# A second break of TensorE, behind the third quarter of Wx Ww

## The chip, the cores and the metric

The kernel runs on all 8 cores of one Trainium2 chip. The metric is the device time of the slowest core in microseconds. Each core has TensorE (matrix products, with its weight loads shown apart), VectorE, ScalarE, GpSimd and SyncE, which issues the DMAs. The cores exchange nothing.

## The reference

```
x = x + 0.5 * ffn(layernorm(x))            # ffn: W2 fwht(silu(W1 x) * (W3 x))
x = x + mixing(layernorm(x) * gamma + beta)
x = x + 0.5 * ffn(layernorm(x))

# in mixing:
w = sigmoid((xn @ Wx) @ Ww + bw)
k, v, r = xn @ Wk, xn @ Wv, sigmoid(xn @ Wr)
state = (1 - w_t) * state + k_t v_t^T;   y_t = r_t state;   out = y @ Wout
```

x is 2 x 1024 x 512, the hidden size is 2048, all in float32. fwht is the Walsh-Hadamard transform along the hidden axis.

## The kernel before, in words

Each core owns 256 tokens and also computes the tokens ahead of them that its mixing needs, so that it starts from 1024 tokens: two chunks of 512. There are three stages: a first feed-forward over all 1024 tokens, the mixing, and a second feed-forward over the 256 own tokens. Large products are done as three passes over split numbers, high by high, high by low and low by high; ScalarE makes a high part and VectorE or GpSimd the low part as a difference.

Two products are moved onto the weights. The Walsh-Hadamard transform is applied to W2, in quarters, during the first feed-forward. And Wx Ww is multiplied out once: this is the first thing that TensorE does, while the tokens are still being loaded and normalised. It is a 512 x 512 x 512 product in plain float32. `small_product(k, ms)` does quarter `k` of its inner dimension for the row blocks `ms`, four of 128x512 into the four `down` banks (line 462); each of these float32 matmuls shows in the profile as two MATMUL and two LDWEIGHTS instructions. The quarters wait for their DMAs, `wx_loaded[k]`.

The order on TensorE is written out by hand, in lines 527 to 548. First the quarters 0, 1 and 2, then the first half of quarter 3 (`small_product(KD - 1, (0, 1))`), the sixteen transposes of the normalised first chunk (line 472), the second half of quarter 3, and then the gate and lin products of the first step (`up`, lines 486 to 488), which wait until all of the transposed input has been split (`xt_ready`).

Behind quarter 0 TensorE has a break: its last matmul signals `rest_wanted`, ScalarE answers with a copy of 512 columns of zeros per partition (from `hid`, cleared by VectorE at the start, into a place of `early` that nothing reads), which signals `rested`, and TensorE waits for that (lines 527 to 531 and 624 to 628). `RESTS` is how many quarters have such a break behind them, `REST_COPIES` how many times 512 columns one copy has. The copy is the first thing in ScalarE's queue. Behind it come, in this order, the high part of the first group's gate weights (`up_high(0, (0,))`, line 567), the high parts of the four transposed tiles (line 189), the high part of the lin weights, and the four copies of Wx Ww out of PSUM (line 635). VectorE clears `hid`, normalises the first chunk, takes the low part of the gate weights (line 696), then the low parts of the transposed tiles (line 196), the last of which lets the gate products begin.

Engines run their queues in order and meet at semaphores. Chunk 1 is transposed after the second step's first gate and lin products.

Of the kernel before, what the change touches and what calls it, by code (L numbers as in the profile page):

```python
# [21 lines left out]
ACT = mybir.ActivationFunctionType  # L22

P = 128
# [8 lines left out]
TC = 512  # L33
# [165 lines left out]
def first_feed_forward(nc, block, signals, sh, x_in, w1g, w3g, w2t, wxt, ww, had_in, ident_in, gamma, beta, bw, w2p, wxw, mix_in, early,  # L199
# [11 lines left out]
    DQ = D // NQ  # L211
    QT = NB // NQ
    UP_ON_DVE = 4
    RESTS = 1
    REST_COPIES = 1
    TRANSFORM_AT = {(3, 0): 0, (5, 0): 1, (6, 1): 2, (7, 1): 3}
    FLY_HI_AT = {(2, 0): 0, (4, 0): 1, (5, 1): 2, (6, 1): 3}
    UPS_HI_AT = {3: 2, 4: 3, 7: 4, 8: 5, 11: 6, 12: 7}
# [3 lines left out]
    with ExitStack() as ctx:  # L222
        def sb(name, shape, dt=F32):
            return ctx.enter_context(nc.sbuf_tensor(f"ffn1_{name}", shape, dt))

        def sem(name):
            return signals.enter_context(nc.semaphore(f"ffn1_{name}"))
# [9 lines left out]
        hid = sb("hid", [P, HT, TC])  # L237
# [12 lines left out]
        def blocks(t):  # L250
            return t.rearrange("p (n d) -> p n d", d=DQ)
# [6 lines left out]
        fly_hi, fly_lo = blocks(eighth(3)), blocks(eighth(4))  # L258
        wx_sb, ww_sb, wxw_sb = (early[:, i, :].rearrange("p (k d) -> p k d", d=D) for i in (5, 6, 7))
        out_stage = blocks(wb1_f32[:, 4:6, :].rearrange("p a c -> p (a c)"))  # L260
        rest_out = early[:, 3:5, :].rearrange("p a (n t) -> p (a n) t", t=TC)[:, 0:REST_COPIES, :]
        slots = [(hid_hi[:, s], hid_lo[:, s]) for s in range(2)]
        slots += [slot_of(eighth(i)) for i in (5, 6, 7)]
        slots += [slot_of(sh.xn_r[:, :, :].rearrange("p n d -> p (n d)"))]
# [10 lines left out]
        rest_source = sem("rest_source")  # L275
        rest_wanted = sem("rest_wanted")
        rested = sem("rested")
# [180 lines left out]
        def _(pe):  # L458
            def small_product(k, ms):
                pe.wait_ge(wx_loaded[k], 32)  # L460
                for m in ms:
                    last = nc.tensor.matmul(down[m][:, :], wx_sb[:, k, m * P:(m + 1) * P], ww_sb[:, k, :],  # L462
                                            start=(k == 0), stop=(k == KD - 1))
                    if k == KD - 1:
                        last.then_inc(wxw_done, 1)
                return last
# [59 lines left out]

            for k in range(KD - 1):
                last = small_product(k, range(KD))
                if k < RESTS:
                    last.then_inc(rest_wanted, 1)  # L530
                    pe.wait_ge(rested, k + 1)
            small_product(KD - 1, (0, 1))
            pe.wait_ge(ident_loaded, 16)
            for j in range(TPC):
# [23 lines left out]
        def _(act):  # L558
            def up_high(g, ms=(0, 1)):
                b = g % 2  # L560
                if g >= 2:

                    last_use = max(n for n in range(STEPS) if SEQ[n][0] == g - 2)
                    act.wait_ge(lin_done, HT * (last_use + 1))
                for m in ms:
                    act.wait_ge(up_loaded[m][b], 16 * (g // 2 + 1))
                    nc.scalar.activation(w_hi[b][m], raw[b][m], ACT.Copy).then_inc(ups_hi, 1)  # L567
# [53 lines left out]
                act.wait_ge(mix_loaded[n], 16)  # L621
                nc.scalar.activation(mix_split[n][0], mix_raw[n], ACT.Copy).then_inc(mix_hi, 1)

            for i in range(RESTS):
                act.wait_ge(rest_source, 1)
                act.wait_ge(rest_wanted, i + 1)
                zeros = hid[:, 0, :].unsqueeze(1).to_broadcast([P, REST_COPIES, TC])
                nc.scalar.activation(rest_out, zeros, ACT.Copy).then_inc(rested, 1)
            up_high(0, (0,))
            for j in range(TPC):  # L630
                transposed_high(nc, act, sh.xt(0), first_bank[j], j, transposed, j + 1).then_inc(xt_hi_ready, 1)
# [1055 lines left out]
def build(nc, x, in_history, w1g, w3g, w2t, wxt, ww, wk, wv, wr, wo, bw, gamma, beta, had, ident, masks, out):  # L1687
    def scratch(name, shape, dt=F32):
        return nc.dram_tensor(name, shape, dt, kind="Internal").ap()
    w2p = scratch("w2p", [NG, P, HT, D])  # L1690
    wxw = scratch("wxw", [P, KD, D])
    wr_v, wk_v, wv_v, wo_v = (w.rearrange("(k p) d -> p k d", p=P) for w in (wr, wk, wv, wo))
    with ExitStack() as ctx:
        sh = Shared(nc, ctx)

        raw_loaded = [[ctx.enter_context(nc.semaphore(f"ffn2_raw{m}_loaded{b}")) for b in range(2)] for m in (1, 3, 2)]
        early = alias(nc, "early", [P, 8, 4 * D], F32)
        mix_w = ctx.enter_context(nc.sbuf_tensor("mix_w", [P, 4, 2, KD, D], F32R))
        mix_split = [[mix_w[:, n, i] for i in range(2)] for n in range(4)]
        block = ctx.enter_context(nc.Block())  # L1700
        ffn1 = first_feed_forward(nc, block, ctx, sh, x, w1g, w3g, w2t, wxt, ww, had, ident, gamma, beta, bw, w2p, wxw,
                           (wr_v, wk_v, wxw, wv_v), early, mix_w, mix_split)
        mix = mixing(nc, block, ctx, sh, ffn1, w1g, w3g, w2p, raw_loaded, wo_v, masks, in_history, mix_split)
        second_feed_forward(nc, block, ctx, sh, mix, w1g, w3g, w2p, raw_loaded, out.rearrange("(n p) d -> p n d", p=P))
# [53 lines left out]
```

## Time and profile before

| | us |
|---|---|
| median of 3 runs | 488.97 (488.93 to 489.12) |
| the profiled execution, device time | 488.78 |
| its span, slowest core (6) | 487.0 |
| spans of the 8 cores | 484.9 to 487.0 |
| TensorE busy in that core | 475.8 (98%) |
| VectorE, ScalarE, GpSimd busy | 290.7, 164.3, 100.0 |
| first matmul, first gate product in that core | starts at 4.50, at 27.31 |

The span runs from the first to the last instruction of a core; the device time has some 1.8 us around it. Times of rows are microseconds from the span's start. PE is TensorE's matmuls, PEld its weight loads, ACT ScalarE, DVE VectorE, POOL GpSimd. Matmuls are pipelined: one has begun before the one ahead of it has ended, and their ends are modelled, so that the distance from start to start says more than one's duration.

### The profile page before, as it was taken

To read this page: it belongs to the slowest core of one execution; us is meant where nothing else is said; L and a number is where in the kernel's file an instruction comes from. 1 tells how busy PE (TensorE), PEld (TensorE's weight loads), DVE (VectorE), ACT (ScalarE), POOL (GpSimd) and SP (SyncE) were. 2 spreads that over 40 slices of the span, in tenths; PEclk is the share of its full clock that TensorE was granted. 3 is DMA by queue.
4 is the path that set the end of the run, shared out by engine and by line. 5 is a ranking of instruction groups with operands and counts; after the bars stand their busy time and mean duration, and the time that the engine had idled before them with its cause. 6 is when DMAs were issued, how large, how long until landed. Compare 5 with 4: busy or idle time off the path is not lost.

```text
span 487.0 us, 6480 instructions; the slowest of 8 cores (484.9 to 487.0 us)
## 1 busy us (share of the span) xinstructions
PE 475.8 (98%) x2566; PEld 399.3 (82%) x2566; DVE 290.7 (60%) x460; ACT 164.3 (34%) x255; POOL 100.0 (21%) x43
## 2 busy tenths in 40 slices
PE   5999999999999999999999999999999999999997
PEld 2478888888888888888888889988898887899996
DVE  2489898887552433443353589976584206586563
ACT  0183354336602230221222412333223122755541
POOL 0000000002710312070325523000000003484640
PEclk9899999999999999999999999999999999999999
DMA  8996035342480112020052021000000023456611
GB/s 229 256 307 212 1 86 151 100 138 66 151 255 4 43 44 86 1 86 1 0 172 88 1 87 59 1 2 0 1 0 1 1 86 128 178 186 205 193 67 43
DMA packets 27437, 45.30 MB, mean 93 GB/s; under 512 B 1552, under 2 KB 16144, under 8 KB 27152
## 3 DMA queue, kind: packets, MB, share of 16 engines
q1 hardware_dynamic: 27408, 44.90, 29.9%
q8 instruction: 20, 0.33, 0.3%
q14 instruction: 9, 0.07, 0.1%
HBM read 39.13 MB, written 5.77 MB: 92 GB/s over the span
## 4 chain that ended last, share of the span: by engine, by line
PE 94%; DVE 3%; ACT 1%; issue 1%; DMA 1%; SPq 0%; DVEq 0%; ACTq 0%
PE mix_pj L1233 9%; PE ffn_gate L486 6%; PE ffn_down L521 6%; PE ffn_lin L486 6%; PE ffn_gate L487 6%; PE ffn_down L523 6%; PE ffn_gate L488 6%; PE ffn_down L522 6%; PE ffn_lin L488 6%; PE ffn_lin L487 6%; PE mix_row L1233 5%; PE ffn_down L462 4%; PE mix_lv L1309 3%; PE ffn_gate L950 2%; PE ffn_lin L950 2%; PE ffn_gate L951 2%
## 5 line engine op out<-in xcount | busy, mean ns | idle before, releaser
L724 DVE TENSOR_TENSOR x<-x,ffn_down 128x512 f32<-128x512 f32 x64 | 43.4, 685 | 28.3 <-PE ffn_down L523 28.3
L705 DVE TENSOR_TENSOR ffn_hid<-ffn_silu,ffn_lin 128x512 f32<-128x512 f32 x32 | 22.0, 686 | 59.9 <-PE ffn_lin L488 53.6
L1233 PE MATMUL mix_pj<-xt,mix_w 128*128 128x256 f32 (+1 forms) x336 | 55.4, 318 | 0.0
L1233 PEld LDWEIGHTS mix_pj<-xt,mix_w 128*128 128x128 f32 x336 | 46.9, 189 | 3.9
L684 DVE TENSOR_TENSOR early<-early 128x1024 f32<-128x1024 f32 x32 | 38.7, 1219 | 0.5
L435 POOL TENSOR_TENSOR wb<-raw,wb 128x1024 fp32r<-128x1024 f32 x4 | 11.1, 2807 | 127.6 <-ACT wb L567 127.6
L587 ACT ACTIVATE ffn_silu<-ffn_gate 128x512 f32<-128x512 f32 x32 | 18.9, 592 | 54.3 <-PE ffn_gate L488 54.3
L1226 POOL TENSOR_TENSOR wb<-raw,wb 128x1024 fp32r<-128x1024 f32 x2 | 4.8, 2395 | 102.8 <-ACT wb L1527 102.8
L462 PE MATMUL ffn_down<-early 128*128 128x512 f32 x32 | 19.0, 755 | 6.6 <-DMA early<-in_ww 4.5
L486 PE MATMUL ffn_gate<-xt,wb 128*128 128x512 f32 x64 | 25.0, 391 | 0.2 <-DVE xt L196 0.2
L486 PE MATMUL ffn_gate<-xt,ffn_wb 128*128 128x512 f32 x64 | 25.0, 390 | 0.0
L487 PE MATMUL ffn_gate<-xt,wb 128*128 128x512 f32 x64 | 24.9, 390 | 0.0
L487 PE MATMUL ffn_gate<-xt,ffn_wb 128*128 128x512 f32 x64 | 24.9, 389 | 0.0
L488 PE MATMUL ffn_gate<-xt,wb 128*128 128x512 f32 x64 | 24.9, 389 | 0.0
L488 PE MATMUL ffn_gate<-xt,ffn_wb 128*128 128x512 f32 x64 | 24.9, 389 | 0.0
L488 PE MATMUL ffn_lin<-xt,ffn_wb 128*128 128x512 f32 x64 | 24.9, 389 | 0.0
L486 PE MATMUL ffn_lin<-xt,wb 128*128 128x512 f32 x64 | 24.9, 389 | 0.0
L487 PE MATMUL ffn_lin<-xt,wb 128*128 128x512 f32 x64 | 24.9, 389 | 0.0
L488 PE MATMUL ffn_lin<-xt,wb 128*128 128x512 f32 x64 | 24.9, 389 | 0.0
L486 PE MATMUL ffn_lin<-xt,ffn_wb 128*128 128x512 f32 x64 | 24.9, 389 | 0.0
L487 PE MATMUL ffn_lin<-xt,ffn_wb 128*128 128x512 f32 x64 | 24.9, 389 | 0.0
L1233 PE MATMUL mix_row<-mix_w,xt 128*128 128x512 f32 x96 | 24.1, 400 | 0.0
(208 smaller groups left out, 1188.5 us busy)
## 6 DMA issues: line engine op xcount, KB each, us to landing
raw<-in_w1g SPq DMA_DIRECT2D x16, 512.0 KB, 5.7
raw<-in_w3g SPq DMA_DIRECT2D x16, 512.0 KB, 6.9
raw<-w2p SPq DMA_DIRECT2D x14, 512.0 KB, 6.3
early<-in_w2t SPq DMA_DIRECT2D x4, 1024.0 KB, 9.6
w2p<-ffn_wb_f SPq DMA_DIRECT2D x8, 384.0 KB, 5.4
early<-in_wxt SPq DMA_DIRECT2D x4, 256.0 KB, 6.7
early<-in_ww SPq DMA_DIRECT2D x4, 256.0 KB, 7.2
x<-in_x SPq DMA_DIRECT2D x4, 256.0 KB, 6.2
```

Of the source, the lines that this page charges most:

```text
L462: last = nc.tensor.matmul(down[m][:, :], wx_sb[:, k, m * P:(m + 1) * P], ww_sb[:, k, :], start=(k == 0), stop=(k == KD - 1))
L486: nc.tensor.matmul(psum[:, :], hi[:, k, cols], xt_hi[c][:, k, :], start=(k == 0), stop=False)
L487: nc.tensor.matmul(psum[:, :], hi[:, k, cols], xt_lo[c][:, k, :], start=False, stop=False)
L488: last = nc.tensor.matmul(psum[:, :], lo[:, k, cols], xt_hi[c][:, k, :], start=False, stop=(k == KD - 1))
L521: nc.tensor.matmul(down[t][:, :], hh[:, h, cols], hi[:, h, :], start=(h == 0), stop=False)
L522: nc.tensor.matmul(down[t][:, :], hh[:, h, cols], lo[:, h, :], start=False, stop=False)
L523: last = nc.tensor.matmul(down[t][:, :], hl[:, h, cols], hi[:, h, :], start=False, stop=(h == HT - 1))
L684: nc.vector.tensor_tensor(dst[:, :, i], src[:, :, 0], src[:, :, 1], (ALU.add, ALU.subtract)[i]).then_inc(flown, 1)
L705: nc.vector.tensor_tensor(hid[:, h, :], silu[:, h, :], lin[h][:, :], ALU.mult).then_inc(hid_done, 1)
L724: nc.vector.tensor_tensor(xt, xt, down[t][:, :], ALU.add).then_inc(added, 1)
L950: nc.tensor.matmul(psum[:, 0:width], hi[:, k, cols], xt_hi[:, k, :], start=(k == 0), stop=False)
L1233: last = nc.tensor.matmul(psum, lhs[a][:, kk, lcols], rhs[e][:, kk, rcols], start=(i == 0), stop=(i == len(steps) - 1))
```

## The change

The two numbers `RESTS` and `REST_COPIES` go; a tuple `REST_BEHIND` names the quarters that have a break behind them, 0 and 2. TensorE signals and waits behind each of them, and ScalarE does two copies of 512 columns, each into a place of its own, in its queue ahead of everything else that it does. Nothing else is changed.

```
-    RESTS = 1
-    REST_COPIES = 1
+    REST_BEHIND = (0, 2)
...
-        rest_out = early[:, 3:5, :].rearrange("p a (n t) -> p (a n) t", t=TC)[:, 0:REST_COPIES, :]
+        rest_out = early[:, 3:5, :].rearrange("p a (n t) -> p (a n) t", t=TC)
...
             for k in range(KD - 1):
                 last = small_product(k, range(KD))
-                if k < RESTS:
+                if k in REST_BEHIND:
                     last.then_inc(rest_wanted, 1)
-                    pe.wait_ge(rested, k + 1)
+                    pe.wait_ge(rested, REST_BEHIND.index(k) + 1)
             small_product(KD - 1, (0, 1))
...
-            for i in range(RESTS):
-                act.wait_ge(rest_source, 1)
+            act.wait_ge(rest_source, 1)
+            for i in range(len(REST_BEHIND)):
                 act.wait_ge(rest_wanted, i + 1)
-                zeros = hid[:, 0, :].unsqueeze(1).to_broadcast([P, REST_COPIES, TC])
-                nc.scalar.activation(rest_out, zeros, ACT.Copy).then_inc(rested, 1)
+                nc.scalar.activation(rest_out[:, i, :], hid[:, 0, :], ACT.Copy).then_inc(rested, 1)
             up_high(0, (0,))
```

## Rows read from the trace of the kernel before

**Rows 1.** The cores: span, mean granted TensorE clock.
```profile
core 0: 484.9 us, clock 1.000
core 2: 485.1 us, clock 1.000
...
core 6: 487.0 us, clock 0.996
```
**Rows 2.** The page, busy time of the engines of core 6 (share, instructions).
```profile
PE 475.8 (98%) x2566; PEld 399.3 (82%) x2566; DVE 290.7 (60%) x460; ACT 164.3 (34%) x255; POOL 100.0 (21%) x43
```
**Rows 3.** Waits of TensorE in core 6: us in total, times, longest.
```profile
PE ffn_down L462 <- DMA early<-in_ww: 4.5, 1, 4.5
PE ffn_down L462 <- ACT early L628: 2.1, 1, 2.1
PE mix_row L1384 <- DVE xn L172: 0.6, 1, 0.6
PE ffn_gate L950 <- DVE xt L196: 0.5, 1, 0.5
```
**Rows 4.** Timeline of core 6: start, duration, engine, line, instruction, idle before it.
```profile
4.50 6.56 PE L462 MATMUL ffn_down<-early 128*128 128x512 f32 x8 [4.50 <-DMA early<-in_ww]
...
11.14 1.28 ACT L628 ACT_TABLE_LOAD   x1 [11.14 <-PE ffn_down L462]
...
12.44 0.63 ACT L628 ACTIVATE early<-ffn_hid 128x512 f32<-128x512 f32 x1
...
13.12 10.55 PE L462 MATMUL ffn_down<-early 128*128 128x512 f32 x20 [2.06 <-ACT early L628]
...
18.75 1.06 ACT L567 ACTIVATE wb<-raw 128x1024 fp32r<-128x1024 f32 x1 [5.69 <-DMA raw<-in_w1g]
...
19.84 1.22 DVE L696 TENSOR_TENSOR wb<-raw,wb 128x1024 fp32r<-128x1024 f32 x1 [3.34 <-ACT wb L567]
...
23.50 1.04 PE L472 MATMUL ffn_gate<-ident,xn 128*128 128x128 f32 x8
...
24.14 1.09 ACT L189 ACTIVATE xt<-ffn_gate 128x512 fp32r<-128x512 f32 x2 [4.33 <-PE ffn_gate L472]
...
24.77 1.29 DVE L196 TENSOR_TENSOR xt<-ffn_gate,xt 128x512 fp32r<-128x512 f32 x2 [3.70 <-ACT xt L189]
...
27.31 0.50 PE L486 MATMUL ffn_gate<-xt,wb 128*128 128x512 f32 x1 [0.18 <-DVE xt L196]
```
**Rows 5.** Timeline of TensorE in core 2.
```profile
12.92 8.85 PE L462 MATMUL ffn_down<-early 128*128 128x512 f32 x20 [2.06 <-ACT early L628]
...
25.42 0.50 PE L486 MATMUL ffn_gate<-xt,wb 128*128 128x512 f32 x1 [0.18 <-DVE xt L196]
```
**Rows 6.** Timeline of TensorE's weight loads in core 2, around the break.
```profile
9.84 0.19 PEld L462 LDWEIGHTS ffn_down<-early 128*128 128x128 f32 x1 [0.24 <-issue]
12.92 0.30 PEld L462 LDWEIGHTS ffn_down<-early 128*128 128x128 f32 x2 [2.89 <-ACT early L628]
13.46 0.19 PEld L462 LDWEIGHTS ffn_down<-early 128*128 128x128 f32 x1 [0.24 <-issue]
13.89 0.19 PEld L462 LDWEIGHTS ffn_down<-early 128*128 128x128 f32 x1 [0.24 <-issue]
```
**Rows 7.** The same in core 6.
```profile
9.78 0.34 PEld L462 LDWEIGHTS ffn_down<-early 128*128 128x128 f32 x1 [0.52 <-issue]
...
13.65 0.29 PEld L462 LDWEIGHTS ffn_down<-early 128*128 128x128 f32 x1 [0.24 <-issue]
```
**Rows 8.** Windows of cores 2, 6, 6: length, busy by engine, PEclk, DMA share, GB/s.
```profile
14.00:20.00 6.00, 6.00 (x16) 2.65 (x15) 3.78 (x9) 1.06 (x1) 0.00 (x0) 1.00 1.01 311
...
14.00:20.00 6.00, 6.00 (x11) 2.38 (x10) 2.55 (x8) 1.06 (x1) 0.00 (x0) 0.74 1.01 321
...
23.10:25.10 2.00, 2.00 (x17) 1.71 (x16) 0.33 (x1) 0.96 (x2) 0.00 (x0) 1.00 1.02 303
```

## The prediction

> **What bounds the kernel now.** First the cores: the profiled execution took 488.78 us outside and 487.0 us as the span of its slowest core, 6; cores 0 and 2 were shorter and are the only ones with a mean granted clock of 1.000 [rows 1]. Then the busy shares: TensorE is busy 98% of the span [rows 2]. The list of waits shows how little it stands idle: 4.5 us for the first weights, 2.1 us for the break that is there already, then 0.6 and 0.5 us far behind [rows 3]. So whatever is put between two TensorE instructions lengthens the run unless a later wait swallows it. The timeline shows the stage of the change [rows 4]: 8 instructions for the first quarter of Wx Ww (each float32 matmul is two of them), an idle stretch from 11.06 to 13.12 us with ScalarE's table load and copy inside it, then 20 more instructions without a gap, of which 16 are the second and third quarters and 4 half of the last, the transposes, the last 4, and at 27.31 us the first gate product, which waits for VectorE's low part of the transposed input.
>
> What comes behind is the same for every core: core 6 has 487.0 - 27.31 = 459.69 us from the first gate product to the end, core 2 has 485.1 - 25.42 = 459.68 [rows 1, 4, 5]. A core that gets there 1.9 us later ends 1.9 us later. That is the view on which most rests: over those two cores nothing in the last 460 us gives a late start back.
>
> **The first break, part by part.** It is the nearest row for the second. In core 6 the matmuls end at 4.50 + 6.56 = 11.06 us; ScalarE's table load begins at 11.14 and takes 1.28, the copy begins at 12.44 and takes 0.63, and TensorE goes on at 13.12 [rows 4]. The idle time is 2.06, and without the table load (with the 0.02 behind it) 0.76 us remain: 0.08 for the signal there, 0.63 copy, 0.05 back.
>
> But idle time is not the whole price, since matmuls overlap. The weight loads of core 2, which was at full clock on both sides of the break, show it [rows 6]. The last weight load ahead of the break begins at 9.84, the first behind it at 12.92 (two are merged in that row), the third at 13.46. Undisturbed ones follow each other at 13.89 - 13.46 = 0.43 us, so the third would have begun at 9.84 + 3 x 0.43 = 11.13. The break cost 13.46 - 11.13 = 2.33 us, 0.27 more than its idle time: the last matmul has to run out and the first weights have to be loaded with nothing beside it. Less the table load, 2.33 - 1.28 = 1.05, and less the 0.02 behind it 1.03; I take 1.04.
>
> **What the change does.** The first break stays as it is: the same semaphores, one copy of 512 columns; the broadcast over one copy was the same 512 columns. Its output lies at the same place. I cost that edit at nothing; the copy is 0.63 us and even a changed form could only move it by part of that.
>
> Added: one signal on the last matmul of the third quarter, one wait on TensorE, one copy 128x512 on ScalarE. In core 6 the third quarter ends four spacings before the end of the 20 instructions, at 13.12 + 10.55 - 4 x 0.43 = 21.95 us. There:
> - TensorE. Queued behind its wait are the first half of the last quarter, the transposes, and all the rest. All of it moves by the price of a break. The input of this half has long landed and ScalarE has nothing in hand, so nothing of the break lies beside other work that TensorE needed.
> - No table load: ScalarE runs the same function at 18.75 behind the first copy with no table load ahead of it [rows 4]. So the price is that of the first break without it, 1.04 us.
> - ScalarE. Its queue is in order, and the second copy stands ahead of the split of the first gate weights. That split now starts at 18.75, waiting for its DMA; it would wait for the break: copy 22.03 to 22.66, split 22.68 to 23.74. ScalarE is next wanted for the transposed input at 24.14 + 1.04 = 25.18 [rows 4]. So 1.4 us of cover remain; if they were gone, the lateness would pass one for one into the path.
> - VectorE. The low part of the same weights waits for that split: now 19.84, afterwards 23.77 to 24.99. VectorE is next wanted at 24.77 + 1.04 = 25.81, so 0.8 us of cover are left [rows 4]. The statistics and the normalised tiles come ahead of it: the 3.34 us of idle time before 19.84 begin at 16.50, long before the break.
> - No DMA, GpSimd or SyncE instruction is moved, and no load waits for a signal that comes early enough to matter: loads in this stretch are issued without waits, until the one for Wx Ww's result.
> - Behind the transposes the order is a closed chain, TensorE, ScalarE, VectorE, TensorE, all of it shifted by 1.04. The wait at 27.31 (0.18 us idle) goes on existing at the new place.
>
> The price from both sides. From below: the copy alone, 0.63. From above: the same count for core 6, whose clock was going up and down around its break: 13.65 - 9.78 - 3 x 0.43 = 2.58, less the table load 1.30 us [rows 7]. The value taken, 1.04, comes from the core that was at full clock, as every core is at 21.95. A gain below nothing is excluded for the break itself, since TensorE has no wait behind it that would be shortened before the first gate product, and only 0.18 us there.
>
> **The clock.** The second thing that a break does in this trace. Behind the first one core 6 was granted 0.74 on average from 14 to 20 us, core 2 was granted 1.00 [rows 8]; the 20 instructions took 10.55 in core 6 and 8.85 in core 2, so a fall to 1.2 GHz costs 1.70 us [rows 4, 5]. Core 6 still loaded weights in 0.34 us at 9.78, the size of the half rate, and had at most just come up to 2.4 GHz when its 2.06 us of idle time began; core 2 loaded them in 0.19 us at 9.84 [rows 6, 7], was up longer, and did not fall. The 0.74 over 6 us is 3.1 us at half rate, so core 6 is at full rate again from about 17.1, and the second break has 0.76 us of idle time behind some 4.8 us of matmuls at full rate. So I expect no fall. The page TensorE: Matmul & The Clock Gate of the Trainium skill, section HAM oscillation, warns of idle gaps, and its Part 4 says that transposes do not count as busy for the clock as matmuls do. By that rule a break 1.7 us ahead of 16 transposes is worse placed than one far from them, and the sum would be that of the first rival below; this trace has the transposes at a granted clock of 1.00 [rows 8], with no break near them.
>
> **Sum.** 487.0 + 1.04 = 488.0 us span, 488.78 + 1.04 = 489.8 us for the profiled execution. The median of the three runs, 488.97, is 0.19 above the profiled one; from it 488.97 + 1.04 = 490.0 us. That is 0.21% slower. A measurement of this kernel tells about 0.2%, 0.98 us, from no change, so the forecast lies right at that line: slower, and perhaps not measurably so.
>
> **The rivals.**
> 1. The clock falls again. Idle time and transposes together leave one core with too little to do, and it runs at 1.2 GHz for as long as behind the first break. Price 1.04 + 1.70: 491.7 us. For it: six of eight cores fell behind the first break, and the slowest core alone sets the time. Against it: 0.76 us idle rather than 2.06, and matmuls at full rate right before and for 1.7 us behind. Chance 0.07.
> 2. The second copy costs what the first did, 2.33 us (a table load again, or something of its size): 491.3 us. Against it stands the ScalarE row at 18.75. Chance 0.02.
> 3. Not slower. The fall behind the first break does not happen in the slowest core. It is worth 1.70, more than the new break costs: 488.97 + 1.04 - 1.70 = 488.3 us. The point from which it decides: all eight cores would have to be at 2.4 GHz well before about 11 us, as cores 0 and 2 were, so that their first break leaves the clock alone. For it: two cores did so, and it hangs on when in a core's life its first matmul falls. Against it: nothing ahead of the first break is changed, and the three runs before lie within 0.19 us, so the slowest core seems to fall in all of them. A part of it, or a slack in the last 460 us that the comparison of cores 2 and 6 does not show, would bring 489.0 or so. Chance of both together 0.08.
>
> **How the numbers follow.** 0.83 for the forecast, 490.0 us. Its bounds are 488.97 + 0.63 = 489.6 and 488.97 + 1.30 = 490.3; with the 0.2 us by which runs differ the range is 489.4 to 490.6. It leaves the rivals out, 0.17 together. Within the forecast I give 0.50 to more than 0.2% slower and 0.33 to within 0.2%. Slower: 0.50 + 0.07 + 0.02 = 0.59. The third rival is 0.05 within 0.2% and 0.03 faster. Same: 0.38. Faster: 0.03.
>
> **What would show it.** In the trace after: a second idle stretch of TensorE of 0.7 to 0.8 us behind the 24th of these instructions, a ScalarE copy of 0.63 us in it with no table load; a distance of the weight loads across it longer by 1.04 than three spacings; the first gate product 1.04 us later in a core whose clock does as before; and 459.7 us from there to the end. It is wrong if the granted clock leaves 1.00 again behind the second break (rival 1), if the span from the first gate product to the end is shorter than 459.7 (slack that I did not see), or if the split of the gate weights or its low part ends behind the first transposed tile, so that the cover of 1.4 or 0.8 us was not there.

## The result, and the profile after

The changed kernel takes 490.05 us (median of all its runs), the kernel before 489.2 in as many. Of the comparable runs the medians are 490.04 and 489.04, the ratio is 1.0017 with a 95% interval of 1.0011 to 1.0023: slower by 0.5 to 1.1 us. (Runs in which one die of the chip ran at a lower clock throughout are left out of ratios, and the cores of such a die out of tables and counts of cores, here and below.) The recorded ratio stands for 0.8 us, the two medians are 1.0 us apart; both lie in the interval. The forecast was 490.0 us.

The cores of the changed kernel, with span and mean granted clock:

```profile
core 1: 484.9 us, clock 1.000
...
core 3: 488.2 us, clock 0.997
core 4: 485.8 us, clock 1.000
```

Cores come in two classes, as in [rows 1]: those whose clock fell behind the first break (0.996 or 0.997) and those in which it did not (1.000). Which core is in which class changes from run to run, and in the comparable runs the slowest core is one of the first class. The timeline of core 3, which fell (start, duration, engine, line, instruction, idle time before it):

```profile
4.53 6.69 PE L461 MATMUL ffn_down<-early 128*128 128x512 f32 x8 [4.53 <-DMA early<-in_ww]
...
13.28 8.83 PE L461 MATMUL ffn_down<-early 128*128 128x512 f32 x16 [2.06 <-ACT early L626]
...
21.09 0.19 PEld L461 LDWEIGHTS ffn_down<-early 128*128 128x128 f32 x1 [0.24 <-issue]
...
22.15 0.63 ACT L626 ACTIVATE early<-ffn_hid 128x512 f32<-128x512 f32 x1 [8.92 <-PE ffn_down L461]
22.68 1.04 ACT L566 ACTIVATE wb<-raw 128x1024 fp32r<-128x1024 f32 x1
...
22.83 1.98 PE L461 MATMUL ffn_down<-early 128*128 128x512 f32 x4 [0.72 <-ACT early L626]
23.37 0.19 PEld L461 LDWEIGHTS ffn_down<-early 128*128 128x128 f32 x1 [0.24 <-issue]
23.76 1.22 DVE L694 TENSOR_TENSOR wb<-raw,wb 128x1024 fp32r<-128x1024 f32 x1 [7.06 <-ACT wb L566]
...
25.29 1.09 ACT L189 ACTIVATE xt<-ffn_gate 128x512 fp32r<-128x512 f32 x2 [1.56 <-PE ffn_gate L471]
...
25.92 1.29 DVE L196 TENSOR_TENSOR xt<-ffn_gate,xt 128x512 fp32r<-128x512 f32 x2 [0.94 <-ACT xt L189]
...
28.46 0.50 PE L485 MATMUL ffn_gate<-xt,wb 128*128 128x512 f32 x1 [0.18 <-DVE xt L196]
```

The 20 instructions of [rows 4] have become 16 and 4 with 0.72 us of idle time between them; the copy takes 0.63 and has no table load ahead of it. From the last weight load ahead of the break to the third behind it there are 23.37 - 21.09 = 2.28 us; three spacings of 0.43 are 1.29, so the break costs 0.99. From the first instruction behind the first break to the first gate product it is 28.46 - 13.28 = 15.18 us, against 27.31 - 13.12 = 14.19 in core 6 of before [rows 4]: again 0.99. And 488.2 - 28.46 = 459.74 us are left to the end, against 459.69. The idle times of ScalarE and VectorE ahead of the transposed input, 1.56 and 0.94 us, are the cover that the delayed split of the gate weights still had.

The granted clock of core 3 (length, busy time of the five engines, PEclk, DMA share, GB/s):

```profile
14.00:20.00 6.00, 6.00 (x11) 2.50 (x11) 2.55 (x8) 0.00 (x0) 0.00 (x0) 0.72 1.03 330
20.00:24.00 4.00, 3.28 (x8) 1.25 (x7) 0.24 (x1) 1.57 (x2) 0.00 (x0) 1.00 1.01 265
24.00:28.00 4.00, 4.00 (x22) 2.46 (x20) 3.06 (x5) 2.71 (x5) 0.00 (x0) 1.00 0.75 252
```

The fall behind the first break is as in [rows 8]; over the second break and the transposes the clock is 1.00.

### The profile page after: what moved, and what is told of

The parts are those of the page before. It is cut to its first block, busy times and chain, and to the rows that moved or that the text cites. A ratio compares the mean times of both kernels' runs of the same rounds, so it can differ in the third digit from the quotient of the medians.

```text
span 488.2 us, 6482 instructions; the slowest of 8 cores (484.9 to 488.2 us)
## 1 busy us (share of the span) xinstructions
PE 476.3 (98%) x2566; PEld 399.3 (82%) x2566; DVE 290.9 (60%) x460; ACT 164.9 (34%) x256; POOL 99.9 (20%) x43
## 4 chain that ended last, share of the span: by engine, by line
PE 94%; DVE 3%; ACT 1%; issue 1%; DMA 1%; SPq 0%; DVEq 0%; ACTq 0%
PE mix_pj L1231 9%; PE ffn_gate L485 6%; PE ffn_down L520 6%; PE ffn_gate L487 6%; PE ffn_down L522 6%; PE ffn_lin L487 6%; PE ffn_down L521 6%; PE ffn_lin L486 6%; PE ffn_gate L486 6%; PE ffn_lin L485 6%; PE mix_row L1231 5%; PE ffn_down L461 4%; PE mix_lv L1307 3%; PE ffn_gate L948 2%; PE ffn_lin L948 2%; PE ffn_gate L949 2%
```

## Where the 0.99 us goes: the cores by class

The median spans over 29 runs of the kernel before, from the group of the last experiments, and the 44 of the changed kernel (in brackets the number of cores):

| kernel | fell once (0.996, 0.997) | did not fall (1.000) |
|---|---|---|
| before | 486.8 (122) | 484.65 (110) |
| changed | 487.8 (149) | 485.3 (171) |

The cores that fell pay all of it, 1.0 us. Those that did not pay 0.65 us; the rest is swallowed. In the kernel before, an early core can stand idle for the transposes of the second chunk. Core 0 did, whose first gate product began at 24.34 us:

```profile
PE ffn_down L472 <- DVE xn L172: 0.6, 1, 0.6
```

In the profiled run of the changed kernel no core waits there, and its earliest first gate product begins at 25.13 us. The experiments below show this wait at work. Since the slowest core is one that fell, it does not show in the time.

In a later group the changed kernel was run eight times more. One run was comparable, 490.53 us; its median spans over all these runs are 487.75 (18 cores that fell) and 485.15 (10 that did not), as in the table.

**Which cores fall.** The eight instructions of the first quarter tell it. They begin at 1.2 GHz (weight loads of 0.34 us, of 0.19 once the clock is up [rows 6, 7]), and the earlier it comes up, the shorter they are. In the six profiled kernels with the long first break (before, changed, and four of the experiments below) they took 5.08 to 5.88 us in the 24 cores that did not fall behind it, and 6.00 to 6.69 us in the 24 that fell. So behind the first break, of 2.06 us, it is the cores whose clock came up late that fall, as the prediction read it from cores 2 and 6. The experiments show that this holds for that break alone.

## Experiments: the length and the place of the second break

**Its length.** Three edits of the second copy, 1, 1024 and 2048 columns instead of 512; the first copy stays at 512:

```
-                nc.scalar.activation(rest_out[:, i, :], hid[:, 0, :], ACT.Copy).then_inc(rested, 1)
+                cols = (TC, 1)[i]                       # 1 column
+                nc.scalar.activation(rest_out[:, i, 0:cols], hid[:, 0, 0:cols], ACT.Copy).then_inc(rested, 1)
...
+                n = (1, 2)[i]                           # (1, 4)[i] for 2048
+                zeros = hid[:, 0, :].unsqueeze(1).to_broadcast([P, n, TC])
+                nc.scalar.activation(rest_out[:, i:i + n, :], zeros, ACT.Copy).then_inc(rested, 1)
```

> The changed kernel with a second copy of 1 column instead of 512. ScalarE's copies take 0.63 us for 512 columns and 0.36 for 128, so one column should take about 0.27. Theory (of the 0.98 us of the second break only the copy goes with its length; the signals and the lost overlap stay): idle 0.36 instead of 0.72, price on the weight loads 0.98 - 0.36 = 0.62 us, ratio to the kernel before 1.0010 to 1.0013. Rival (most of the price is the copy): price below 0.4 us. The granted clock as in the changed kernel, 1.00 behind 18 us.

> The changed kernel with a second copy of 1024 instead of 512 columns (the first unchanged). ScalarE takes 0.43 us more for 1024 columns than for 512 (1.06 against 0.63). Theory (the break is paid in full): first gate product 0.43 us later than in the changed kernel for the same clock, ratio to it 1.0009. Rival (from some length on the clock falls to 0.50 behind it): granted clock below 1.00 for some microseconds behind 22 us and 1.7 us more.

> The changed kernel with a second copy of 2048 columns, which makes that break as long as the first with its table load: copy 0.63 + 3 x 0.43 = 1.92 us, idle about 2.01, price 2.27 us. Theory of the prediction (the clock falls when an idle time like the first comes soon after it came up; behind seven microseconds at full rate it does not): no fall behind the second break, first gate product 1.29 us later than in the changed kernel for the same first half, time 491.3 us. Rival (two microseconds of idle time shortly ahead of the transposes let the clock fall to 0.50 in some cores wherever they stand, as they did in a kernel with only this break, though on a die that was at 0.81 as well): 1.7 us more in these cores, time 493.0 us.

Measured: 489.53 us, 1.0012 (1.0003 to 1.0020), for one column, 490.5 us, 1.0027 (1.0016 to 1.0039), for 1024, 491.11 us, 1.0055 (1.0036 to 1.0075), for 2048; medians of comparable runs, ratios to the kernel before. Copy and weight loads around the break, with 1 column, in core 0:

```profile
20.63 0.19 PEld L461 LDWEIGHTS ffn_down<-early 128*128 128x128 f32 x1 [0.24 <-issue]
21.94 0.30 PEld L461 LDWEIGHTS ffn_down<-early 128*128 128x128 f32 x2 [1.12 <-ACT early L627]
22.48 0.19 PEld L461 LDWEIGHTS ffn_down<-early 128*128 128x128 f32 x1 [0.24 <-issue]
...
21.68 0.20 ACT L627 ACTIVATE early<-ffn_hid 128x1 f32<-128x1 f32 x1 [8.92 <-PE ffn_down L461]
```

with 1024 columns, in core 1:

```profile
20.71 0.19 PEld L461 LDWEIGHTS ffn_down<-early 128*128 128x128 f32 x1 [0.24 <-issue]
...
23.41 0.19 PEld L461 LDWEIGHTS ffn_down<-early 128*128 128x128 f32 x1 [0.24 <-issue]
...
21.77 1.06 ACT L628 ACTIVATE early<-ffn_hid 128x1024 f32<-128x1024 f32 x1 [8.92 <-PE ffn_down L461]
```

and with 2048, in core 0:

```profile
20.46 0.19 PEld L461 LDWEIGHTS ffn_down<-early 128*128 128x128 f32 x1 [0.24 <-issue]
...
24.02 0.19 PEld L461 LDWEIGHTS ffn_down<-early 128*128 128x128 f32 x1 [0.24 <-issue]
...
21.52 1.91 ACT L628 ACTIVATE early<-ffn_hid 128x2048 f32<-128x2048 f32 x1 [8.92 <-PE ffn_down L461]
```

Each distance less 1.29 is the price of the break:

| columns | copy | price | price less copy |
|---|---|---|---|
| 1 | 0.20 | 0.56 | 0.36 |
| 512 (changed kernel) | 0.63 | 0.99 | 0.36 |
| 1024 | 1.06 | 1.41 | 0.35 |
| 2048 | 1.91 | 2.27 | 0.36 |

The price is the copy plus 0.36 us, whatever the copy. I had taken one column for 0.27; it takes 0.20, and the break came out at 0.56 instead of 0.62. The rival for it, a price below 0.4, is out. The copy is still the larger part, 0.63 of 0.99; of the 0.36, 0.09 are idle time beside the copy (0.72 - 0.63) and 0.27 the overlap lost at both ends of the break.

**The clock behind a long second break.** At 2048 columns it is idle for 2.00 us, as the first is with its table load for 2.06. Three cores, 0, 5 and 7, fell behind the first break only. The other five had not fallen there, and fell behind the second. TensorE of core 1, then of core 0:

```profile
4.46 5.76 PE L461 MATMUL ffn_down<-early 128*128 128x512 f32 x8 [4.46 <-DMA early<-in_ww]
12.28 7.13 PE L461 MATMUL ffn_down<-early 128*128 128x512 f32 x16 [2.06 <-ACT early L628]
21.41 2.95 PE L461 MATMUL ffn_down<-early 128*128 128x512 f32 x4 [2.00 <-ACT early L628]
...
20.00:24.00 4.00, 2.58 (x4) 1.05 (x5) 1.23 (x1) 2.31 (x2) 0.00 (x0) 0.79 1.05 306
24.00:28.00 4.00, 4.00 (x21) 3.08 (x19) 2.07 (x4) 2.60 (x5) 0.00 (x0) 0.79 0.99 297
```

```profile
4.25 6.34 PE L461 MATMUL ffn_down<-early 128*128 128x512 f32 x8 [4.25 <-DMA early<-in_ww]
12.65 8.83 PE L461 MATMUL ffn_down<-early 128*128 128x512 f32 x16 [2.06 <-ACT early L628]
23.48 1.98 PE L461 MATMUL ffn_down<-early 128*128 128x512 f32 x4 [2.00 <-ACT early L628]
```

Ahead of this break core 1 had done 16 instructions in 7.13 us, all at 2.4 GHz, and still it fell: four instructions take 2.95 us instead of 1.98. Core 0, back at 2.4 GHz for some 5 us only, did not. So a long stretch at full clock does not protect a core, as I had it; here it was the cores with the longer one that fell. About 2 us of idle time let the clock fall in a part of the cores, at either place. What chooses the cores at the second break is open: the idle time was 2.00 us in all eight. My forecast for the time, 491.3, came out (491.11), but for the wrong reason: by their mean clocks each of the 48 cores of the six runs fell at least once and most exactly once, and the new falls were in cores that had a fall's worth of room. In two of the six runs a core has 0.993, as after two falls, with spans of 490.9 to 491.5, and these took 492.8 and 493.3 us, which is what the rival said of all.

**Its place.** The second break right ahead of the transposes, with the gate weights' split ahead of the copy:

```
-    REST_BEHIND = (0, 2)
+    REST_BEHIND = (0,)
...
             small_product(KD - 1, (0, 1))
+            pe.wait_ge(rested, 2)
...
             up_high(0, (0,))
+            act.wait_ge(wxw_done, 2)
+            nc.scalar.activation(rest_out[:, 1, :], hid[:, 0, :], ACT.Copy).then_inc(rested, 1)
```

> The second break, of the same 512 columns, is moved four instructions on, right ahead of the sixteen transposes, and ScalarE's split of the first gate weights is put ahead of the second copy, so that it is not delayed. Theory (0.72 us of idle time do not let the clock fall, next to transposes or not): granted clock 1.00 from 18 us on, the same price of about 1 us, time within 0.2 us of the changed kernel, ratio to the kernel before 1.0017. Rival (transposes do not keep the clock up as matmuls do, and idle time right beside them completes the fall): a granted clock of 0.50 for some microseconds between 24 and 30 us in at least one core, and 491.7 us.

Measured 1.0016 (1.0007 to 1.0024), cores that fell at 487.8, the others at 485.2. Core 2:

```profile
13.07 10.55 PE L461 MATMUL ffn_down<-early 128*128 128x512 f32 x20 [2.06 <-ACT early L627]
24.34 1.09 PE L471 MATMUL ffn_gate<-ident,xn 128*128 128x128 f32 x8 [0.72 <-ACT early L630]
...
28.20 0.50 PE L485 MATMUL ffn_gate<-xt,wb 128*128 128x512 f32 x1 [0.18 <-DVE xt L196]
...
24.00:28.00 4.00, 3.66 (x20) 2.38 (x20) 2.34 (x4) 3.25 (x7) 0.00 (x0) 1.00 0.96 282
```

28.20 - 13.07 = 15.13 us, 0.94 more than in the kernel before, and the clock behind this break stays at 1.00 in all eight cores. The rival of the transposes is out for 0.72 us of idle time. The Trainium skill, TensorE: Matmul & The Clock Gate, Part 4, says that transposes do not count for the clock as matmuls do; sixteen of them, 1.8 us in all, right behind the idle time did no harm here, so nothing of that rule shows at this length. The delayed split of the gate weights cost nothing that shows either: with it ahead of the copy, and the break moved, the way to the first gate product is 15.13 us against 15.18, and the ratio 1.0016 against 1.0017.

## Experiments: the table load, and the first break

ScalarE copies one column before its first wait, so that its table is loaded by the time TensorE stops; once with both breaks, once with the first alone:

```
             act.wait_ge(rest_source, 1)
+            nc.scalar.activation(rest_out[:, 7, 0:1], hid[:, 0, 0:1], ACT.Copy)
             for i in range(len(REST_BEHIND)):
```

> Both breaks with ScalarE's table loaded ahead, again. In the undisturbed cores of the first run of it the clock was 1.000 and the spans 484.6 to 485.7 us. Theory (first break shorter by 1.34 us of idle time, no fall to 0.50 behind it, no fall to 0.81): first gate product at 24.0 to 25.7, time 487.3 us, ratio to the kernel before 0.9965. Rival (the fall to 0.50 behind the long first break, a third of it under this stage, is what keeps the clock from 0.81, and without it cores fall to 0.81 here too): mean granted clock 0.994 in most cores and a time of 488.5 us or more.

> One short break behind the first quarter, again. Theory (without a second break the clock goes to 0.81 at about 18 to 20 us for some 14 us, which costs 14 x 0.19 = 2.6 us, and more than the 0.98 us that the second break costs): mean granted clock 0.994, first gate product at about 24.5, time 0.5 to 1.0 us above the kernel with both short breaks. Rival (the 0.81 there came from the chip, whose other die was slow throughout): clock 1.000 and 0.4 to 1.0 us below the kernel with both short breaks.

Measured: both short breaks 487.16 us, ratio to the kernel before 0.9958 (0.9943 to 0.9973); one 487.83, or 487.2 over its comparable runs, ratio 0.9966 (0.9951 to 0.9981). Both beat both kernels, and the two are not told apart: neither the theory for the second (0.5 to 1.0 us above the first) nor its rival (0.4 to 1.0 us below) came out. Cores of the first:

```profile
core 0: 484.7 us, clock 1.000
...
core 6: 485.4 us, clock 1.000
```

and TensorE in core 0 of it, then in core 0 of the kernel with one short break, with the waits of the latter (us in total, times, longest):

```profile
11.56 7.13 PE L461 MATMUL ffn_down<-early 128*128 128x512 f32 x16 [0.72 <-ACT early L627]
...
19.41 1.99 PE L461 MATMUL ffn_down<-early 128*128 128x512 f32 x4 [0.72 <-ACT early L627]
```

```profile
10.56 8.85 PE L461 MATMUL ffn_down<-early 128*128 128x512 f32 x20 [0.72 <-ACT early L627]
...
23.05 0.50 PE L485 MATMUL ffn_gate<-xt,wb 128*128 128x512 f32 x1 [0.18 <-DVE xt L196]
...
PE ffn_down L471 <- DVE xn L172: 1.1, 1, 1.1
```

No profiled core of the two falls to 0.50 behind a break of 0.72 us, though the first one stands where it stood. Six of these 16 cores took 6.15 to 6.74 us for their first eight instructions, as the cores do that fall behind the long break; so the length of the idle time is what the fall needs there. The shorter break is worth 1.34 us of idle time and, in a core that fell, the 1.70 of the fall, 3.0 us. With both breaks nearly all of it arrives: 490.04 us for the changed kernel, 487.12 for this one (medians of comparable runs). With one break, 1.7 us arrive (0.34% of 489). The last line shows what holds that kernel: TensorE waits 1.1 us for the normalised second chunk. Seven of its eight cores wait there, for 0.8 to 1.8 us; with both breaks one does, for 0.2. So the second break is nearly free here, as it takes time in which TensorE would stand idle: medians of the cores with 0.999 or more are 484.7 with two short breaks and 484.45 with one, 0.25 us apart for 0.99 us of TensorE's time. In the kernel with one, two runs had a core at 0.995 and took 488.3 us, against 487.0 for the rest; that is more than the second break costs, but too rare to tell the kernels apart, and neither run has a profile to show where the clock fell.

**No break at all.** `REST_BEHIND = ()`:

> No break at all, on another chip than the first time; there all eight cores went to 0.81 from 14 to 19 us on. Theory (the 0.81 comes whenever eight cores start into the dense products without a break, at a cost of about 14 x 0.19 = 2.6 us in TensorE's time): clock about 0.994, first gate product at 23.2 to 23.7, time 486.5 to 487.5, no faster than with two short breaks. Rival (it was that chip's): clock 1.000, spans held at 484.4 by the second chunk, time 486.8 us, at least 0.3 below the kernel with two short breaks (487.2).

Measured 488.45 us, ratio 0.9980 (0.9969 to 0.9991): above both expectations. The clock was not at 0.81, but in three of the eight profiled cores (1, 3 and 4) it fell elsewhere. Core 1, waits and windows:

```profile
PE ffn_down L471 <- DVE xn L172: 2.4, 1, 2.4
...
40.00:44.00 4.00, 2.25 (x14) 2.28 (x15) 3.93 (x10) 0.40 (x1) 0.00 (x0) 0.80 0.95 247
44.00:48.00 4.00, 4.00 (x17) 3.35 (x16) 4.00 (x7) 2.18 (x5) 0.00 (x0) 0.77 0.27 105
```

Core 3, the wait for its transposed input, which ScalarE could not begin on before the gate weights had landed and its table was loaded:

```profile
PE ffn_gate L485 <- DVE xt L196: 1.9, 1, 1.9
...
18.26 1.28 ACT L566 ACT_TABLE_LOAD   x1 [18.26 <-DMA raw<-in_w1g]
...
24.00:28.00 4.00, 3.67 (x9) 2.94 (x10) 4.00 (x5) 3.45 (x5) 0.00 (x0) 0.58 0.96 295
```

Without the break TensorE comes too early and stands idle for 1.9 to 2.4 us at the next things that it needs, and there the clock falls. The idle time was moved, not removed, and the fall came with it. Waits of up to 1.8 us, in the other five cores, left the clock at 1.00. The table load was moved as well: it now stands ahead of the gate weights' split, and 1.28 of core 3's 1.88 us are its. A kernel without a break and with the table loaded ahead was not run. It would shorten this wait by at most 1.28 us (an estimate from this row) and leave more to the wait for the second chunk, so whether its clock falls, and whether a break is needed at all, is open.

## Experiments on a chip with one die at a lower clock

These runs are of another chip, whose die 0 was at a mean clock below 0.98 in every run, with the kernel before too, so only spans and clocks of the cores 4 to 7 are compared. `REST_BEHIND` is (), (2,), and (0,) and (0, 2) with the table ahead.

> Both breaks are left out; TensorE goes through the four quarters as their data land. Theory (a break is paid in full on TensorE's path, and the clock falls only because of the idle time of the first one): the idle 2.06 us of the first break with its 0.27 us of lost overlap, and the 1.70 us of the fall, are both gone, so a core that fell before starts its first gate product at about 27.3 - 2.33 - 1.70 = 23.3 us with a granted clock of 1.00 throughout. Not all of the 4.0 us arrive at the end: core 0 of the kernel before, which got there at 24.34, stood 0.58 us for the normalised second chunk, so the span is held at about 484.9 and the time comes to about 486.8 us, 0.45% faster than before. Rival 1 (TensorE is not the bound of this stage, the transposed input is): 488.5 or more. Rival 2 (a break is what keeps the granted clock up in the rest of the run): a mean granted clock below 0.99 in the undisturbed runs and a time above 489.

> Only the break behind the third quarter, none behind the first; it now carries ScalarE's table load, so it has some 2.0 us of idle time. Theory (the clock falls when the idle time comes soon after TensorE came up, as behind the first quarter; behind a long stretch at full rate it does not): price 2.28 us, no fall, first gate product at about 23.3 + 2.28 = 25.6 in the late cores, time about 487.4 us. Rival (2 us of idle time ahead of the transposes lets the clock fall wherever they are): granted clock about 0.75 in some six microseconds behind it in most cores, first gate product at about 27.2, time about 489.0 us, as before.

> One break, behind the first quarter, as in the kernel before; but ScalarE does a copy of one column first, so that its table is loaded before TensorE needs it. The idle time of the break is then 0.72 instead of 2.06 us. Theory (the length of the idle time makes the clock fall): no fall in any core, first gate product at 27.3 - 1.3 - 1.7 = 24.3 us in the late cores, span held at about 484.9 to 485.2, time about 487.0 us, 0.4% faster. Rival (any break right behind the coming up of the clock makes it fall): the 20 instructions still take 10.5 us in most cores, time 489.0 - 1.3 = 487.7 us.

> Both breaks as in the changed kernel, with ScalarE's table loaded ahead by a copy of one column. Theory: the second break costs 0.98 us on TensorE here too, so the first gate product is 0.98 us later than with one such break, at about 25.3 us; as cores that get there before about 24.9 us are held by the second chunk anyway, only some 0.4 to 0.7 us of it reach the end: time about 487.5 us. Rival (the second break is paid in full whatever the start): 0.98 us above the kernel with one such break. Rival 2 (two short breaks make the clock fall where one does not): granted clock below 1.00 between 12 and 28 us, time 489 us.

Windows of core 7, first with one short break, then with both:

```profile
20.00:32.00 12.00, 12.00 (x47) 8.54 (x47) 7.11 (x8) 9.16 (x14) 0.00 (x0) 0.81 0.97 295
```

```profile
20.00:32.00 12.00, 11.82 (x56) 8.91 (x55) 7.80 (x9) 8.78 (x14) 0.00 (x0) 1.00 1.02 274
```

With no break and with one short one the granted clock of these cores is 0.81, from 15 to 19 us on and until 30 to 34 us. Core 7 does 47 matmuls in these 12 us instead of 56, though a part of that is its start, 1.3 us later than in the other kernel. By cores:

| breaks | table ahead | mean clock at or below 0.995 | median span |
|---|---|---|---|
| none | no | 28 of 28 | 484.7 |
| first | yes | 30 of 32 | 485.25 |
| both | yes | 4 of 32 | 484.9 |
| second | no | 33 of 44 | 486.5 |
| first (the kernel before) | no | 4 of 44 | 486.5 |

So on this chip the second short break did keep the clock up, which none of my theories had. It gained 0.35 us there. A second break of 2.06 us without the first did not keep it up: the clock of its four profiled cores left 1.00 before 18 us (0.93 to 0.97 from 16 to 18), about when that break began (17.6 to 18.4 us). On the other chip (runs of the same two kernels above) there was no 0.81 to keep away, and nothing to gain. Why a pause of 0.72 us, or a spell at 0.50, avoids it was not settled. Against the expectations: the clocks of the first two rows are not the 1.00 that the theories had, but their spans are close to the 484.9 and the 484.9 to 485.2 us of these theories; where the time that the clock costs is taken up again was not traced. For both breaks, paying the second in full is out, and a lower clock shows in 4 of 32 cores only. For the second break alone the rival came out: the clock fell behind it, and the spans are those of the kernel before.

In the kernel with only the second break, 2.06 us long, TensorE of core 7 shows both:

```profile
20.50 3.53 PE L461 MATMUL ffn_down<-early 128*128 128x512 f32 x4 [2.06 <-ACT early L626]
...
20.00:24.00 4.00, 3.50 (x5) 1.42 (x6) 1.23 (x1) 1.40 (x2) 0.00 (x0) 0.57 1.00 331
```

0.57 behind the break, though 24 instructions had run before it without a gap: the first sign, confirmed by the 2048 columns, that a long stretch of work ahead of the idle time does not keep the clock from falling to 1.2 GHz. Here it was at 0.81 when the break began; there it was at 1.00.

## Why the prediction was right, and where not

- **TensorE is the bound and late cores hand everything on.** Held. 459.7 us from the first gate product to the end, before and after; cores that fell are 1.0 us later (486.8 to 487.8).
- **The price.** 1.04 predicted, 0.99 measured. The idle time was 0.72 rather than 0.76; the rest, 0.27 for the run-out and the weights, held. What I subtracted for the table load was a little too small: with the table loaded, the idle time of a 512 column break is 0.72 at either place, so the load was worth 1.34, not 1.28 with 0.02, and 2.33 - 1.34 is the 0.99.
- **No table load; cover of ScalarE and VectorE.** Held: copy 0.63 without a load, cover left 1.56 and 0.94 us (predicted 1.4 and 0.8), and moving the split ahead of the copy changed nothing.
- **No fall of the clock (rival 1).** The outcome held, at both places and at up to 1.15 us of idle time. Of the two reasons given, the short idle time held: 0.72 us let no core fall, even where the clock had come up late, and 2.06 did. The other, that the clock had been up for some 4.8 us, held for the first break only (5.08 to 5.88 against 6.00 to 6.69 us for the first eight instructions); at the second it is wrong: with 2.00 us idle, five cores that had run at 2.4 GHz throughout 7.13 us fell, and three that had it back for some 5 us did not. That the outcome came out needed the first reason alone.
- **Rival 2** (the price of the first break, 2.33) did not happen.
- **Rival 3** (the first fall absent in the slowest core) did not happen in the changed kernel. Its price was real: with the first break short no profiled core falls, and 2.9 us are gained, 1.34 of them idle time.
- **Slack.** I said that nothing gives a late start back and compared cores 2 and 6. Core 0 of the kernel before already stood waiting for the second chunk, which I left out: cores that did not fall get 0.3 us back. It changed no time, because the slowest core is not among them.
- **Where it came to lie.** A ratio of 0.17% with an interval of 0.11 to 0.23 is on the near side of the 0.2% line, where I had given 0.38, against 0.59 for the far side. A price of 0.99 to start from, 0.20%, would have split these evenly.

## What to carry to other kernels

A stop of an engine that bounds the run costs the stop plus the loss of overlap at its ends: here the copy plus 0.36 us, read off the distance between weight loads and not off the idle time. Look at what is inside an idle stretch that is there already: two thirds of the first break were a table load that a copy of one column moves out of the way, and with it went the fall of the clock: 2.9 us for one line in the changed kernel, and 1.7 in the kernel before. And a gain at the start of the path is worth only what the next transfer or normalisation lets through; without any break TensorE just stood at the following waits, and in three of eight cores its clock fell there.

## What the runs showed of the hardware that I had not expected

- The granted clock fell to 0.50 behind idle times of 1.9 to 2.4 us (in some cores, not in all) and in no profiled core of these kernels behind breaks of 0.29, 0.72 and 1.15 us or waits of up to 1.8 us. At the first break, of 2.06 us, it fell in the cores whose clock had come up late; at a second one of 2.00 us, in the profiled run, in those that had not fallen at the first. A fall costs 1.70 us here (16 instructions in 8.83 instead of 7.13 us).
- A third level, 0.81, for some 14 us from 15 to 19 us on, in all cores of a die on one chip, and on another with the same kernels in none of the comparable runs at that place. The Trainium skill, TensorE: Matmul & The Clock Gate, Part 1, section Seeing it yourself, tells of a limit of 13/16 of the clock once three cores of a die run dense matmuls, held while the load lasts. The level agrees, 13/16 being 0.81, and so does the begin some ten microseconds into the load; that it is held does not. It went back to 1.00 with TensorE busy all the time on both sides, as in core 4 without a break:

```profile
24.00:28.00 4.00, 4.00 (x17) 3.30 (x16) 4.00 (x4) 3.26 (x5) 0.00 (x0) 0.81 0.93 234
...
36.00:40.00 4.00, 4.00 (x19) 3.34 (x18) 3.49 (x17) 1.23 (x2) 0.00 (x0) 1.00 1.05 320
```

- A ScalarE copy of 128 x n float32 takes 0.20 us for 1 column, 0.63 for 512, 1.06 for 1024 and 1.91 for 2048.
